# First layer's gating, normalisation and routing in steps of one batch instead of two

### What does this kernel compute?

```python
# first mixer, after the scan: y is (batch, 512, 256)
y = y + x_main * D_param
y = y * silu(z)                                  # z = second half of xn @ in_proj_w
x = x + res_scale * (y @ out_proj_w) + residual
# first mixture of experts: 14 routed experts, 2 shared, top 2
xf = layernorm(x).reshape(4096, 128)
gates = softmax(xf @ router_w)
top_v, top_i = top_k(gates, 2)
...
x = x + routed_out + shared                      # rms norm, silu(h @ W1) @ W2 per expert
```

### What was edited?

The group of the first layer becomes one batch (four tiles) instead of two (eight tiles). Every loop over groups then runs over eight groups and one more turn, instead of four and one more. `now`, `past` and `after` are one batch each. The second layer's groups are one batch before and after. VectorE's order in a turn becomes gate, pick, add, place, scales, with one batch in each.

```diff
-        SPAN = (2, 1)
+        SPAN = (1, 1)
         GTS = [n * TPB for n in SPAN]
         NGRS = [NB // n for n in SPAN]
...
+        def batches_of(G):
+
+            return range(SPAN[0] * G, SPAN[0] * (G + 1)) if 0 <= G < NGRS[0] else ()
...
             def scale_rows(b):
-                act.wait_ge(ln[1]["num"], b // 2 + 1)
+                act.wait_ge(ln[1]["num"], b // SPAN[0] + 1)
...
-            for b in range(2):
+            for b in batches_of(0):
                 silu_z(b)
             for G in range(NGRS[0] + 1):
-                now = range(2 * G, 2 * G + 2) if G < NGRS[0] else ()
-                past = range(2 * G - 2, 2 * G) if G else ()
-                after = range(2 * G + 2, 2 * G + 4) if G + 1 < NGRS[0] else ()
+                now = batches_of(G)
+                past = batches_of(G - 1)
+                after = batches_of(G + 1)
...
             for G in range(NGRS[0] + 1):
-                now = range(2 * G, 2 * G + 2) if G < NGRS[0] else ()
+                now = batches_of(G)
                 for b in now:
                     gate_y(b)
                 if G:
...
                     place_group(0, G - 1)
                 for b in now[1:2]:
                     add_o(b)
+                if now:
                     scales(G)
...
             def logits_of(b):
-                at_least(pe, gt[0]["slot"], b // 2)
+                at_least(pe, gt[0]["slot"], b // SPAN[0])
                 for q in range(TPB):
-                    at_ = (b % 2 * TPB + q) * E0
+                    at_ = (b % SPAN[0] * TPB + q) * E0
```

### What does the profiler show before the change?

How to read it: one execution, slowest core, us unless ns; L and a number is a source line. 1 busy time by engine, 2 the same in 40 slices (tenths; PEclk the granted TensorE clock), 3 DMA queues, 4 the chain that set the end, 5 groups by cost and what they waited for, 6 DMA issues and landing times.

```text
span 1200.8 us, 16011 instructions
## 1 busy us (share of the span) xinstructions
PE 893.1 (74%) x4818; PEld 679.4 (57%) x4818; DVE 859.7 (72%) x1491; ACT 738.4 (61%) x1461; POOL 745.9 (62%) x551
## 2 busy tenths in 40 slices
PE   1999478777777787776579999948777499999400
PEld 1663356566666666665457777725556377777300
DVE  6325599999999999757567777655766688988522
ACT  2338688888888888633358888745565266666300
POOL 1130489899999999716774444477455745552675
PEclk9996598999999999899779999967877599999755
DMA  3000575567777668101125775221011245552222
GB/s 108 5 9 4 163 237 173 177 206 205 187 195 212 187 185 224 49 14 40 53 75 149 202 200 161 56 66 51 27 36 36 63 122 156 175 162 75 71 79 70
DMA packets 137975, 140.09 MB, mean 117 GB/s; under 512 B 15418, under 2 KB 97316, under 8 KB 137892
## 3 DMA queue, kind: packets, MB, share of 16 engines
q1 hardware_dynamic: 128884, 122.18, 35.2%
q0 software_dynamic: 8192, 16.79, 4.8%
q10 hardware_dynamic: 816, 0.11, 0.1%
HBM read 76.65 MB, written 62.39 MB: 116 GB/s over the span
## 4 chain that ended last, share of the span: by engine, by line
PE 42%; DVE 20%; ACT 14%; POOL 13%; issue 8%; DMA 2%; DVEq 0%; SPq 0%; POOLq 0%; ACTq 0%; PEldq 0%
PE ps L1522 7%; DVE arena L1180 7%; PE ps L1524 6%; PE ps L1523 6%; POOL big L630 5%; POOL arena L582 5%; PE ps L1610 2%; PE ps L1580 2%; PE ps L1795 2%; ACT arena L775 2%; ACT arena L765 2%; DVE h_lo L1376 2%; PE ps L1754 2%; PE ps L1868 2%; PE ps L1618 2%
## 5 line engine op out<-in xcount | busy, mean ns | idle before, releaser
L582 POOL TENSOR_TENSOR arena<-arena 128x1024 f32<-128x1024 f32 x128 | 299.2, 2369 | 36.1 <-DVE arena L1180 32.1
L1180 DVE TENSOR_TENSOR_SCAN arena<-arena,ps 128x1024 f32<-128x1024 f32 x128 | 284.8, 2270 | 20.7 <-PE ps L1610 12.8
L607 POOL DMA_INDIRECT xs<-hx,slot x128 | 127.0, 992 | 99.7 <-DVE slot L1258 63.8
L630 POOL DMA_INDIRECT big<-ys,back x128 | 123.5, 965 | 72.7 <-issue 38.4
L1580 PE MATMUL ps<-ident,arena 128*128 128x128 f32 x1088 | 149.0, 288 | 17.6 <-POOL arena L582 14.8
L1580 PEld LDWEIGHTS ps<-ident,arena 128*128 128x128 f32 x1088 | 131.3, 150 | 25.2 <-POOL arena L582 20.9
L775 ACT ACTIVATE arena<-arena,bT 128x256 f32<-128x256 f32 x344 | 145.5, 494 | 0.0
L1610 PE MATMUL ps<-ident,arena 128*128 128x128 f32 x688 | 102.1, 296 | 55.7 <-DVE arena L1180 41.4
L1610 PEld LDWEIGHTS ps<-ident,arena 128*128 128x128 f32 x688 | 81.1, 150 | 98.5 <-ACT arena L775 80.2
L764 ACT ACTIVATE arena<-softplus_dt,Aneg 128x512 f32<-128x512 f32 x128 | 91.7, 717 | 41.8 <-DVE arena L1180 41.8
L597 POOL CAST wb_hi<-w_raw 128x512 fp32r<-128x512 f32 (+1 forms) x52 | 38.6, 743 | 120.1 <-PE ps L1524 120.1
(11 more groups left out here) (274 smaller groups left out, 2066.8 us busy)
## 6 DMA issues: line engine op xcount, KB each, us to landing
xs<-zero SPq DMA_DIRECT2D x16, 2304.0 KB, 11.0
arena<-bc_rows SPq DMA_DIRECT2D x64, 512.0 KB, 5.3
x_blk<-xs SPq DMA_DIRECT2D x52, 256.0 KB, 2.8
ys<-tail SPq DMA_DIRECT2D x52, 256.0 KB, 2.6
w_raw<-in_L_ffn_w SPq DMA_DIRECT2D x58, 128.0 KB, 2.3
w_raw<-in_L_ffn_Wg SPq DMA_DIRECT2D x23, 128.0 KB, 2.4
w_raw<-in_L_ffn_Wu SPq DMA_DIRECT2D x23, 128.0 KB, 2.4
w_raw<-in_L_ffn_Wd SPq DMA_DIRECT2D x23, 128.0 KB, 2.5
```

Of the source, the lines that this page charges most:

```text
L582: nc.gpsimd.tensor_tensor(hc[M % 3], h[N % 3], row.unsqueeze(1).to_broadcast([P, NG, L]), ALU.mult)\
L607: pool.indirect_dma_start(out=xs, out_offset=bass.IndirectOffsetOnAxis(ap=slot[:, q, t:t + 1], axis=0), in_=hx[:, t, :], in_offset=None).t ...
L630: pool.indirect_dma_start(out=yg[:, b, t, q, :], out_offset=None, in_=ys[0:NBLK[k] * R, :], in_offset=bass.IndirectOffsetOnAxis(ap=back[:, ...
L1180: nc.vector.tensor_tensor_scan(h[N % 3].rearrange("p g t -> p (g t)"), dA[N % 2].rearrange("p g t -> p (g t)"), ps[N % 2][:, :, :].rearran ...
```

### How fast was the old version?

| | |
|---|---|
| measured, median of 3 (lowest to highest) | 1201.08 us (1199.35 to 1202.41) |
| profiled execution: time, span | 1202.61 us, 1200.8 us |
| granted TensorE clock, mean | 0.875 |
| busy share of the span: PE, DVE, ACT, POOL | 74%, 72%, 61%, 62% |
| the stage of the change | about 508 to 605 us |
| its TensorE clock, 548 to 569 us and 589 to 602 us | 0.92 and 0.50 |
| busy from 548 to 569 us (21 us): PE, DVE, ACT, POOL | 15.12, 14.27, 8.25, 16.18 us |
| one issue of the scatter on GpSimd, with the gap behind it | 0.96 + 0.30 us, 64 of them |

### What was predicted before the run?

The barrier's opening, set by VectorE's closed ring, was taken to bound the end. Six turns of 14.3 us and one of 12.4 meant 29 us later, perhaps 2 for clock, less 1.0 and perhaps 1: about +28, 1229 us, range 1219 to 1238.

### Did it help?

The kernel now needs 3.4% more time.

The changed kernel takes 1243.18 us (median of 8 runs, 1240.85 to 1244.45), against 1202.37 us for the kernel before on the same chips (8 runs). The ratio is 1.0336, 95% interval 1.0319 to 1.0353: 40.8 us slower. The forecast was 1229 us, with a range of 1219 to 1238 us.

The account below looks back on a forecast made before the run.

Parts of the forecast that it names:

- pick: VectorE's 12 short steps behind the logits in each turn: from 3.7 to about 3.0 us for one batch.
- place: VectorE's working out of a batch's row numbers in each turn: 1.4 us for one batch.
- scales: VectorE's 24 short steps per turn, about 4 us, not shortened by halving the group; 3.7 us to their result.
- the stage and its ring: VectorE's loop before the barrier: a closed cycle of dependent steps, 14.3 us for one batch against 10.1 a batch before.
- first row numbers: First result of VectorE's loop for the scatter: earlier, at about 535.5 us, as it waits for one batch.
- head: Part of a turn from the start of the rows to the first reduce: 8.1 us before, about 4.6 for one batch.
- the term for the lower clock: TensorE, less busy in the stage, may get its lower clock: perhaps 2 us more.
- the forecast's own terms: Last row numbers 29 us later, perhaps 2 more for TensorE's clock, 1.0 and perhaps 1 back behind the barrier: about +28.
- the last row numbers: End of VectorE's loop before the barrier: 633.7 us after six turns of 14.3 and one of 12.4, 29 later.
- add and moments: VectorE's steps behind pick in each turn: 1.65 us for one batch.
- The rival: Waits in VectorE's loop close up, about 9.8 us a batch, stage ends at 604 us, time stays 1200; chance same 0.03.
- What was given back: Behind the barrier, the scatter ends near 644 inside the shared jobs: the 1.0 us TensorE wait and perhaps 1 more.

### Why the direction was right and the size wrong

**What was right: the stage and its ring.** The forecast was that each turn of VectorE is a closed ring (scales, normalised rows, transposes, logits, pick, add, place, scales), that a turn of one batch takes far more than half of a turn of two, that the turns set when the barrier in front of the experts opens, and that the end follows the barrier. The traces show it. The barrier opens 43.1 us later and the kernel ends 40.7 us later. With the placing of rows moved behind the scales, off the ring, the kernel took 1236.09 us instead of 1243.18, although the first row numbers then came 4.0 us later.

**The main cause of the 40.8 us has two parts: what each turn costs whatever it holds, 26.9 us, and TensorE's lower clock, 14.5 us.** They are measured on the two sides of one run, the changed kernel with idle transposes, so their sum is no test of its own (41.4 us, as the kernel before took 0.6 us less beside that run).

First, a turn of one batch takes 13.7 us at full TensorE clock, against 18.9 us for two batches in the kernel before at the same clock. Per two batches that is 27.4 - 18.9 = 8.5 us more. By the rows of the two traces with the clock held up these are 3.5 us for a second run of scales (2 x 3.56 instead of 3.66), 2.3 for pick (2 x 2.93 instead of 3.59), 0.9 for place (2 x 1.38 instead of 1.86) and 1.8 for a second head from the rows to the first reduce (2 x 4.15 instead of 6.49): they sum to 8.5. VectorE's short steps and the hand-overs are paid once per turn, whatever the turn holds. From the first row numbers to the last this makes seven turns and 96.1 us instead of three turns and 57.7 us, and the first come 5.3 us earlier, which leaves the barrier 33 us later than in the kernel before at the same clock. The kernel before makes no time out of the 4.3 us by which its barrier then opens earlier: TensorE waits 3.1 us for the scattered rows instead of 1.0, and the start of the second block moves by 0.2 us. In the kernel's time this part is 26.9 us: the changed kernel with idle transposes on TensorE took 1228.66 us, beside 1201.78 us for the kernel before.

Second, TensorE idles longer in each turn (5.8 us in front of the row transposes, against 2.65 before), its granted clock falls from 0.92 to between 0.63 and 0.82, and its steps on the ring take longer. This part is 14.5 us: the same idle transposes, 36 in a turn and read by nobody, brought the clock of the turns to 1.00 and the changed kernel from 1243.18 to 1228.66 us. In the kernel before idle transposes (16 in a turn, 36 in the last) brought nothing (1201.57 us), so the clock's cost in time came with the change. It is a lower bound: some 2.6 us of the first part belong to the clock as well, as said below.

**The step that failed: the term for the lower clock, put at "perhaps 2 more" for the whole stage.** It was 14.5 us by the run with idle transposes: 1.9 us in each of seven turns (15.6 against 13.7 us), 13.2 in all, and 1.1 in front of the first row numbers. The mechanism was named in the forecast, and only its size was missed. The rows show how it came about. After 5.8 us of idle time TensorE ran the four row transposes in 1.12 us instead of 0.66, the gated transposes in 1.91 instead of 1.04, the logits in 1.73 instead of 1.04. The projection of y, 3.76 instead of 2.05 us, ended behind the pick, so that VectorE waited 0.64 us for it and the ring ran through TensorE there. The profile before held the warning, in its chain of waits (start, us, what):

```profile
553.30 1.12 PE ps L1682 x4
554.41 1.71 PE ps L1665 x8
556.12 1.99 PE ps L1691 x16
...
595.47 3.24 PE ps L1691 x16
```

Each turn already had row transposes of 1.12 us beside those of 0.66 that the forecast went by, and gated transposes of 1.7 us or more beside those of 1.04 to 1.09. In the last turn, where TensorE had nearly nothing beside the ring, the clock was 0.50 and the same 16 logits took 3.24 us against 1.99 two turns earlier.

With this term at 14.5 the forecast would have been 1229 + 12.5 = 1241.5 us. That this comes so near is in part luck, as two smaller misses cancel (below), and as the forecast's own terms, 29.3 + 2 - 2 us, make 1230.4 us and not 1229. Counted at the last row numbers, forecast for 633.7 us without the clock and measured at 647.6, the 13.9 us between them are 2.8 from a later first result, 2.1 the other way from shorter turns at full clock, and 13.2 from the clock in the turns.

The Trainium skill ("TensorE: Matmul & The Clock Gate", under "What's actually happening") says that "the default state is throttled, and activity releases the throttle". The trace agrees: nothing but 4.1 us of idle transposes a turn took the clock from 0.69 to 1.00.

**Terms that held, and two that were off the other way.** Pick was put at 3.0 us and took 2.96, add and moments 1.65 and 1.70, place 1.4 and 1.38, scales 3.7 and 3.55 (22 short instructions, not 24). The head was put at 4.6 us, with the logits at 0.6; at full clock it is 4.15 with logits of 1.04, and the gated transposes overlap with the copy of the rows. So the turn without the clock was 13.7, not 14.3 us, and all seven, at full clock, come to 96.1 us where 98.2 were forecast: 2 us the other way. The first row numbers came at 538.3 us, not 535.5: TensorE ran at the lower clock there too, 1.97 us for the gated transposes of the first batch and 3.52 for its projection, against 1.09 and 2.05 before. The run with idle transposes did not mend this, as its first ones come behind that projection (3.78 us there). So some 2.6 us of the 26.9 above are the clock's as well, an estimate from these rows.

The Trainium skill ("VectorE: DVE Perf Modes", "The TRN2 errata — SBUF-src ops pay a fixed extra latency per instruction") gives (N + 151) / 0.96 ns for a float32 tensor_tensor add of N elements. As an estimate from that formula, 8 elements take 166 ns, 56 take 216 and 112 take 274. The trace agrees: 0.17, 0.22 and 0.27 to 0.28 us for VectorE's tensor_tensor rows of these widths. Going from 112 to 56 columns saves 0.06 us of 0.28.

**The rival.** The strongest way not to be slower was that the waits inside the ring close up, leaving 9.8 us of VectorE work for a batch. VectorE's busy time in a turn was in fact 9.87 us, but its wait for the logits stayed, 4.59 us in a turn at the lower clock and 2.65 at the full one: in the order of the changed kernel only the gate stands in that gap. The placing of the batch before can go there too, and that order was 7.1 us faster (1236.09 us).

**What was given back.** The scatter, which ended in front of the first block before and cost TensorE a wait of 1.0 us, now has its last issue end at about 659.4 us, 16 us ahead of the block's start at 675.8 us, and that wait is gone. From the barrier to that start it is 26.82 us instead of 27.65, which is 0.8 of the 2.4 us between the barrier's delay and the span's. The other 1.6 us arise behind it and stay open; runs of one kernel differ by more (1199.35 to 1206.42 us).

### What carries over to other kernels?

Before a group is halved, write its turn as a ring and split each part into what scales with the group and what is paid per turn. Here 3.5 of 3.7 us of the scales, 2.3 of 3.6 us of the pick and 1.8 of 6.5 us from the rows to the first reduce stayed in each further turn, and only a first result 5.6 us earlier came back. Then ask what the change does to TensorE's idle time: where TensorE stands on the ring and idles once per turn, a longer or emptier turn can also slow its part of the ring, as it did here, and one run with idle matmuls in the gap tells how much of the time that is.

### What was not expected of the hardware?

- Useless work made the kernel faster: 36 transposes a turn, 4.1 us of TensorE each time, gave 14.5 us back in the changed kernel and 10.7 us in the kernel before with its scales doubled.
- A delay on VectorE cost more than itself: 3.8 us more of its steps in a turn of two batches lengthened that turn by 6.8 us, as the clock fell from 0.92 to 0.72. With idle transposes that held the clock at 0.93, the turn was only 3.6 us longer.
- The same idle work did not hold the clock everywhere. In the kernel before with its scales doubled, the 36 transposes ended 2.4 us ahead of the next rows; the row transposes of the first batch took 0.66 us, those of the second 1.12 us again, and the clock of that turn was 0.93. In the changed kernel it was 1.00.
- Of VectorE's short instructions, those with no wait between them start 0.08 us apart, and those chained by a semaphore 0.20 us apart, at much the same duration, 0.15 to 0.17 us: the 3.55 us of scales are nearly all chain.
